# Bias through the PSUM bank, x scaled in VectorE's sum, and conversions spread over the weight units

**Profiler page.** How to read it: one execution, slowest core, us unless ns; L and a number is a source line. 1 busy time by engine, 2 the same in 40 slices (tenths; PEclk the granted TensorE clock), 3 DMA queues, 4 the chain that set the end, 5 groups by cost and what they waited for, 6 DMA issues and landing times.

```text
span 1476.3 us, 20470 instructions; the slowest of 8 cores (1466.3 to 1476.3 us)
## 1 busy us (share of the span) xinstructions
PE 1383.0 (94%) x6930; PEld 639.7 (43%) x6930; DVE 728.0 (49%) x1230; ACT 437.6 (30%) x732; POOL 479.1 (32%) x264
## 2 busy tenths in 40 slices
PE   1899999997999999999999999999989989988996
PEld 1444444443444444444444444444434434434443
DVE  5566432751364265156236426515545555565554
ACT  3555433213232322322323232232213222222211
POOL 1005254553352535253525253525042012121200
PEclk9999999998999999999999999999999989999998
DMA  9921147999632314132313231412496123413012
GB/s 257 238 77 50 23 75 100 121 132 129 90 58 58 58 29 86 30 57 47 69 29 61 54 57 30 86 30 57 162 315 236 58 104 125 172 57 114 30 58 86
DMA packets 34196, 136.77 MB, mean 93 GB/s; under 512 B 4272, under 2 KB 12592, under 8 KB 26928
## 3 DMA queue, kind: packets, MB, share of 16 engines
q0 software_dynamic: 14272, 54.70, 24.4%
q1 hardware_dynamic: 19824, 80.77, 15.8%
HBM read 164.97 MB, written 37.75 MB: 137 GB/s over the span
## 4 chain that ended last, share of the span: by engine, by line
PE 79%; DVE 8%; DMA 5%; issue 4%; ACT 1%; POOL 1%; SPq 1%; DVEq 0%; ACTq 0%; POOLq 0%
PE ps L460 49%; PE ps L516 13%; PE ps L447 7%; PE ps L563 3%; PE ps L546 3%; DMA gt<-mid 2%; DMA tsum<-x 2%; DVE mid L763 2%; DVE bst L726 1%; DMA ring<-x 1%; PE ps L430 1%; DVE tmp L847 1%; PE ps L529 1%; DVE mid L859 1%; DVE g L941 1%
## 5 line engine op out<-in xcount | busy, mean ns | idle before, releaser
L460 PE MATMUL ps<-xn,ring 128*128 128x512 bf16 x2240 | 508.1, 380 | 13.7 <-ACT tmp L651 13.0
L460 PE MATMUL ps<-tsum,ring 128*128 128x512 bf16 x1680 | 387.1, 380 | 4.7 <-POOL ring L375 2.5
L847 DVE TENSOR_TENSOR tmp<-tmp,ps 128x512 f32<-128x512 f32 x210 | 143.6, 686 | 438.1 <-PE ps L460 437.0
L460 PEld LDWEIGHTS ps<-xn,ring 128*128 128x128 bf16 x2240 | 218.5, 98 | 282.3 <-issue 22.5
L460 PEld LDWEIGHTS ps<-tsum,ring 128*128 128x128 bf16 x1680 | 164.3, 98 | 205.9 <-issue 10.3
L651 ACT ACTIVATE tmp<-ps 128x512 f32<-128x512 f32 x210 | 124.4, 595 | 371.1 <-PE ps L460 370.1
L367 POOL DMA_DIRECT2D ring<-wp x70 | 38.7, 556 | 486.6 <-PE ps L460 446.4
L447 PE MATMUL ps<-xn,ring 128*128 128x512 bf16 x640 | 142.4, 382 | 2.8 <-ACT xn L595 2.7
L419 POOL TENSOR_TENSOR ring<-ring 128x2048 f32<-128x2048 f32 x10 | 45.1, 4513 | 169.8 <-ACT ring L680 169.8
L859 DVE TENSOR_TENSOR mid<-mid,tmp 128x512 bf16<-128x512 bf16 x84 | 92.2, 1098 | 14.5 <-DVE tmp L847 14.5
L447 PEld LDWEIGHTS ps<-xn,ring 128*128 128x128 bf16 x640 | 62.2, 98 | 77.4 <-issue 6.7
(11 more groups left out here) (107 smaller groups left out, 1091.9 us busy)
## 6 DMA issues: line engine op xcount, KB each, us to landing
ring<-wp POOLq DMA_DIRECT2D x80, 512.0 KB, 8.4
tsum<-x SPq DMA_DIRECT2D x16, 1024.0 KB, 10.6
ring<-x SPq DMA_DIRECT2D x10, 1024.0 KB, 6.3
out<-ring SPq DMA_DIRECT2D x10, 1024.0 KB, 4.3
gt<-mid SPq DMA_DIRECT2D x64, 128.0 KB, 2.7
wob<-wo POOLq DMA_DIRECT2D x16, 512.0 KB, 23.3
tmp<-x SPq DMA_DIRECT2D x6, 1024.0 KB, 14.0
xn<-wob SPq DMA_DIRECT2D x12, 512.0 KB, 15.5
```

What stands on the lines that cost most here:

```text
L460: mm = e.matmul(ps[bank][:, :], wpart(s, fixed[p])[:, k * 128:(k + 1) * 128], moving[p][h][:, k * 512:(k + 1) * 512], start=(first and k = ...
L847: e.tensor_tensor(dst, dst, ps[bank][:, :], ALU.add).then_inc(d_add, 1)
```

**Starting point.**

| What | Value |
|---|---|
| Time, median of 3 | 1477.94 us (1477.67 to 1478.81) |
| The profiled execution: time, span of its slowest core | 1477.97 us, 1476.3 us |
| Spans of the 8 cores | 1466.3 to 1476.3 us |
| Busy: TensorE, VectorE, ScalarE, GpSimd | 94%, 49%, 30%, 32% |
| Sixteen matmuls of 512 columns at full granted clock | 3.62 us |
| ScalarE's copy of one 128x512 bank (L651), mean | 595 ns |
| GpSimd's bias sum (L419), mean | 4513 ns |
| L941 (VectorE, 128x32), median and longest of 16 | 301 ns, 4497 ns |
| VectorE idle before L897: for TensorE, for GpSimd (x in ring) | 61.9 us, 14.2 us |
| Granted clock, 1180 to 1200 us and 1300 to 1320 us | 0.66, 0.83 |

**Task.**

```python
x1 = _layernorm(x)                       # input of the first layer
xn = _rmsnorm(x1, rms_w, EPS)
out_gate = silu(xn @ Wga.T) * (xn @ Wgb.T)
f = sigmoid(xn @ Wf.T + Wf_b)
z = (xn @ Wz.T) * sigmoid(xn @ Wzg.T)
h = _linear_scan(bf16(f), bf16(z))       # h_t = f_t * h_(t-1) + z_t
y = (bf16(out_gate) * h) @ Wout.T + Wout_b
x = x + (y + x1)                         # the residual: x + layernorm(x) + y
h = _layernorm(x)                        # second layer: 32 experts of rank 16
g = softmax(h @ Wr.T) on the 2 largest scores, normalised to 1
out = V-product of (g * (h @ U))
x = x + out * (0.9 + 0.2 * (g @ sigmoid(attr @ Wa[0])))
```

**Change tried.** Step R and GpSimd's bias sum are taken out. ScalarE now writes the output bias plus the layer norm's offset into the PSUM bank ahead of each W product (step B), the product accumulates on it, and VectorE's sum computes x * scale + bank in one instruction; it waits for the load of x itself. The ring has four banks: G's transpose shares bank 4 with the scores, and bank 5 joins the ring. The conversions of wo (16 pieces), u and v (now four pieces each) are issued one piece per weight unit, for units 1 to 24, instead of four pieces in each of units 1 to 4 and u and v whole in unit 5.

```diff
 def tail_order():
-        steps.append(((-1, c) if c < 4 else (max([4 * c - 4] + [u + 2 for u in used[c - XSLOT:c - XSLOT + 1] if c >= XSLOT]), -2),
-                      ("R", c, 0)))
...
+    users = []
+    for key, step in sorted(steps):
+        if step[0] == "W":
+            r = len(users)
+            if r < WB:
+                steps.append(((-1, r), ("B",) + step[1:]))
+            else:
+                at, kind, k = users[r - WB]
+                steps.append(((at + 1, 0.5) if kind == "W" else (at, 4.5 + 0.1 * k), ("B",) + step[1:]))
+            users.append((key[0], "W", 0))
+        elif step[0] == "V":
+            users += [(key[0], "V", k) for k in range(ND)]
...
-    wbanks = (1, 2, 0)
-    WB = len(wbanks)
+    wbanks = (5, 1, 2, 0)
...
 # GpSimd
-                if 1 <= u < 1 + ND:
-                    for j in range(4):
-                        w = slice(j * 4 * 512, (j + 1) * 4 * 512)
-                        e.dma_start(out=wob_h[(u - 1) * 128:u * 128, w], in_=wo_h[(u - 1) * 128:u * 128, w]).then_inc(l_wob, 16)
-                elif u == 1 + ND:
-                    e.dma_start(out=ub_h[:, :], in_=u_h[:, :]).then_inc(l_ub, 16)
-                    e.dma_start(out=vb_h[:, :], in_=v_h[:, :]).then_inc(l_vb, 16)
-            e.wait_ge(l_bout, 16)
-            for c in range(NC):
-                e.wait_ge(a_res, c + 1)
-                e.tensor_tensor(X[c % XSLOT], X[c % XSLOT], bout, ALU.add).then_inc(g_res, 1)
+                if 1 <= u < 17:
+                    n, j = divmod(u - 1, 4)
+                    w = slice(j * 4 * 512, (j + 1) * 4 * 512)
+                    e.dma_start(out=wob_h[n * 128:(n + 1) * 128, w], in_=wo_h[n * 128:(n + 1) * 128, w]).then_inc(l_wob, 16)
+                elif 17 <= u < 21:
+                    w = slice((u - 17) * 2048, (u - 16) * 2048)
+                    e.dma_start(out=ub_h[:, w], in_=u_h[:, w]).then_inc(l_ub, 16)
+                elif 21 <= u < 25:
+                    w = slice((u - 21) * 2048, (u - 20) * 2048)
+                    e.dma_start(out=vb_h[:, w], in_=v_h[:, w]).then_inc(l_vb, 16)
...
 # TensorE, step W (waits of the first banks left out)
-                    if r >= WB:
-                        e.wait_ge(d_ring, r - WB + 1)
...
+                    e.wait_ge(a_pre, pre_at[(c, n)])
...
-                                      start=(k == 0), stop=(k == KD - 1))
+                                      start=False, stop=(k == KD - 1), skip_group_check=True)
...
 # TensorE, steps H and G
+                    if products:
+                        e.wait_ge(a_gt, products)
...
+                    e.wait_ge(a_sc, scores)
...
-                        mm = e.transpose(psb[5][:, k * 128:(k + 1) * 128], gu[c % 2][:, k * 128:(k + 1) * 128], idbf[:])
+                        mm = e.transpose(psb[4][:, k * 128:(k + 1) * 128], gu[c % 2][:, k * 128:(k + 1) * 128], idbf[:])
...
 # ScalarE
-                if kind == "R":
-                    x = X[c % XSLOT]
-                    e.wait_ge(l_X[c % XSLOT], 16 * (c // XSLOT + 1))
-                    e.activation(x, x, AF.Identity, bias=qq[:, 2 * c:2 * c + 1], scale=pp[:, c:c + 1]).then_inc(a_res, 1)
+                if kind == "B":
+                    r = ring_at[("W", c, n)] - 1
+                    if r >= WB:
+                        e.wait_ge(d_ring, r - WB + 1)
...
+                    e.activation(ps[wbanks[r % WB]][:, :], bout[:, n * 512:(n + 1) * 512], AF.Identity,
+                                 bias=qq[:, 2 * c:2 * c + 1]).then_inc(a_pre, 1)
...
 # VectorE, step W
                     if n == 0:
-                        e.wait_ge(g_res, c + 1)
-                    e.tensor_tensor(xs, xs, ps[wbanks[r % WB]][:, :], ALU.add).then_inc(d_ring, 1)
+                        e.wait_ge(l_X[c % XSLOT], 16 * (c // XSLOT + 1))
+                    e.scalar_tensor_tensor(xs, xs, pp[:, c:c + 1], ps[wbanks[r % WB]][:, :], ALU.mult, ALU.add).then_inc(d_ring, 1)
```

More of the change, by code:

```diff
@@ L28 @@
 XSLOT = 6
+WB = 4
 SLOTS = 3
@@ L54, in tail_order @@
     steps = [((i, 0), ("W", c, n)) for i, (c, n) in enumerate(w)]
-    used = []
+    last = -2
     for c in range(NC):
-        at = max(w.index((c, ND - 1)) + 2, used[-1] - 3 if used else 0)
-        used.append(at + 5)
-        steps.append(((-1, c) if c < 4 else (max([4 * c - 4] + [u + 2 for u in used[c - XSLOT:c - XSLOT + 1] if c >= XSLOT]), -2),
-                      ("R", c, 0)))
+        at = max(w.index((c, ND - 1)) + 2, last + 2)
+        last = at
         steps += [((at - 1, -1), ("N", c, 0)), ((at, 1), ("T", c, 0)), ((at + 1, 2), ("H", c, 0)),
                   ((at + 4, 3), ("G", c, 0)), ((at + 5, 4), ("V", c, 0))]
+    users = []
[10 more added lines that the diff above has]
+            users += [(key[0], "V", k) for k in range(ND)]
     return [s for _, s in sorted(steps)]
@@ L204, in build_program @@
         sem, ("p_aw", "p_t1", "p_proj", "p_prod", "p_w", "p_t2", "p_sc", "p_hu", "p_g", "p_v"))
-    a_aw, a_ln, a_xn, a_ev1, a_grp, a_copy, a_fn, a_res, a_r2, a_h2, a_t2, a_sc, a_exp, a_gt, a_step = map(
-        sem, ("a_aw", "a_ln", "a_xn", "a_ev1", "a_grp", "a_copy", "a_fn", "a_res", "a_r2", "a_h2", "a_t2", "a_sc", "a_exp",
+    a_aw, a_ln, a_xn, a_ev1, a_grp, a_copy, a_fn, a_pre, a_r2, a_h2, a_t2, a_sc, a_exp, a_gt, a_step = map(
+        sem, ("a_aw", "a_ln", "a_xn", "a_ev1", "a_grp", "a_copy", "a_fn", "a_pre", "a_r2", "a_h2", "a_t2", "a_sc", "a_exp",
               "a_gt", "a_step"))
@@ L211, in build_program @@
                   "d_var2", "d_nb2", "d_h2", "d_t2", "d_negm", "d_gu", "d_step"))
-    g_tsum, g_wsum, g_res = sem("g_tsum"), sem("g_wsum"), sem("g_res")
+    g_tsum, g_wsum = sem("g_tsum"), sem("g_wsum")
     grp_at = {g: i + 1 for i, g in enumerate(GROUPS)}
@@ L236, in build_program @@
     w_at = {u: i + 1 for i, u in enumerate(s for s in STEPS if s[0] == "W")}
+    pre_at = {u[1:]: i + 1 for i, u in enumerate(s for s in STEPS if s[0] == "B")}
     def chain_at(c):
@@ L330, in _ @@
             load_X(5)
-            e.wait_ge(l_ub, 16)
+            e.wait_ge(l_ub, 64)
             e.dma_start(out=u_sb, in_=ub_h[:, :]).then_inc(l_u, 16)
@@ L335, in _ @@
             wait_result_read(e, NW - 1, 3)
-            e.wait_ge(l_vb, 16)
+            e.wait_ge(l_vb, 64)
             e.dma_start(out=v_sb, in_=vb_h[:, :]).then_inc(l_v, 16)
@@ L497, in _ @@
                 product(w, P4, bA, False)
-            r = 0
+            r = scores = products = 0
             for kind, c, n in STEPS:
@@ L537, in _ @@
                         e.wait_ge(a_sc, c)
+                    if products:
+                        e.wait_ge(a_gt, products)
+                    scores += 1
                     for k in range(KD):
@@ L552, in _ @@
                         e.wait_ge(a_gt, c)
+                    e.wait_ge(a_sc, scores)
+                    products += 1
                     for k in range(4):
-                        mm = e.transpose(psb[5][:, k * 128:(k + 1) * 128], gu[c % 2][:, k * 128:(k + 1) * 128], idbf[:])
+                        mm = e.transpose(psb[4][:, k * 128:(k + 1) * 128], gu[c % 2][:, k * 128:(k + 1) * 128], idbf[:])
                     mm.then_inc(p_g, 1)
@@ L676, in _ @@
             for kind, c, n in STEPS:
-                if kind == "R":
-                    x = X[c % XSLOT]
-                    e.wait_ge(l_X[c % XSLOT], 16 * (c // XSLOT + 1))
-                    e.activation(x, x, AF.Identity, bias=qq[:, 2 * c:2 * c + 1], scale=pp[:, c:c + 1]).then_inc(a_res, 1)
+                if kind == "B":
+                    r = ring_at[("W", c, n)] - 1
+                    if r >= WB:
+                        e.wait_ge(d_ring, r - WB + 1)
+                    elif r == 0:
+                        e.wait_ge(l_bout, 16)
+                        e.wait_ge(d_add, 3 * (NW - 2) + 1)
+                    elif r == 3:
+                        wait_result_read(e, NW - 1, 4)
+                    else:
+                        e.wait_ge(d_add, 3 * (NW - 1) + (1 if r == 1 else 3))
+                    e.activation(ps[wbanks[r % WB]][:, :], bout[:, n * 512:(n + 1) * 512], AF.Identity,
+                                 bias=qq[:, 2 * c:2 * c + 1]).then_inc(a_pre, 1)
                 elif kind == "N":
@@ L709, in _ @@
                         e.wait_ge(p_v, 4 * c)
-                    e.activation(guT, psb[5][:, 0:ER], AF.Identity).then_inc(a_gt, 1)
+                    e.activation(guT, psb[4][:, 0:ER], AF.Identity).then_inc(a_gt, 1)
         @block.vector
```

**Estimate beforehand.** TensorE sets the time, busy for 94% of the span, so only its waits and the slow matmuls behind them can be won back. 11 + 22 + 9 - 4 = 38 us, so 1440 us, 1431 to 1453 in 8 of 10 cases.

**Effect.** The kernel now needs 2.9% less time.

The changed kernel takes 1435.45 us (1434.73 to 1436.0 in 4 runs) against 1478.38 us of the kernel before on the same chip: a ratio of 0.971, 95% interval 0.9696 to 0.9723, faster by 43 us. In some executions the cores of one die are slower, at a lower granted clock; all times here are of executions without that, which leaves two of the conversions spread alone and one of the sums that nobody waits for.

What follows compares the result with a forecast made beforehand.

Steps and rivals of the forecast that it cites:

- The first half: Early products: issuing one conversion piece per weight unit removes the burst behind TensorE's 9.9 us stop and slow matmuls; about 11 us.
- The second half: TensorE's stops of 7.9 + 5.5 + 4.6 + 4.3 us vanish, 22 us, plus about 9 us of slow matmuls.
- 4 us taken off for prefills and loads: Second half: cost of 64 ScalarE prefills at 0.6 us each, mostly hidden, plus remaining waits for loads; 4 us for both.
- three causes: Second half: GpSimd's 4.5 us sum before VectorE, ScalarE's scaling blocking its queue until x landed, and the collision; all vanish.
- The collision: Second half: a VectorE operation of 0.30 us lasted as long as GpSimd's sum, 4.50 us; this vanishes.
- The slow matmuls: Matmuls behind large TensorE stops run slowly: 1.8 us at the early stop, about 9 us more behind five large ones.
- The strongest way to the other side: Prefill last at every V step and weight product: 16 chunks lose 64 us against 42 won, 1500 us; slower 0.05.

**Why the prediction was right.**

**The outcome.** The forecast was 1440 us, and the kernel came to 1435.5 us from 1478.4. The main cause is GpSimd in the second half: with nothing but its bias sums taken out of the kernel before (the bias is then missing), the time fell to a ratio of 0.9836, about 24 of the 43 us.

**The first half, put at 11 us.** The step was: conversions queued in bursts, stores of gated tiles late behind them, VectorE and ScalarE waiting in turn, TensorE stopped for 9.9 us with slow matmuls behind. Spreading the conversions alone gave a ratio of 0.9919, 12 us. With the change a gated tile's store landed in 2.1 us where it had taken 20.5 in that stretch, and the waits of the early products for ScalarE fell from 13.0 to 5.5 us. The Trainium skill, page "DMA: Bandwidth & Descriptors", section "Issuing engines are not separate DMA queues", says that transfers started by different engines run on the same 16 DMA engines and interleave; this trace agrees: the stores left from another queue than the conversions and still waited, with those engines at least 90% busy in 38 of 40 slices of 240 to 345 us.

**The second half, put at 22 us of stops and 9 us of slow matmuls.** With 4 us taken off for prefills and loads this half was to win 27 us; changed alone it gave 31 (1449.4 from 1480.3). The prediction named three causes without splitting them: GpSimd's sum on the path of x, the same sum holding VectorE operations, and ScalarE's scaling, which waits for x. Without GpSimd's sums, and with three banks and ScalarE's scaling as before, 24 us were won. Moving ScalarE's scaling of two chunks later on top brought the ratio from 0.9836 to 0.9778, 6 to 9 us more: ScalarE had stood 4.1 us before x of chunk 6, with the layer norm of another chunk waiting behind it. After these two nothing was left that the changed second half has over it (0.9785), so the gain does not need the fourth bank and the prefill, by which the changed kernel carries the bias.

**The collision.** That GpSimd's sum holds VectorE operations was read from one operation of 0.30 us that took 4.50 beside it. It was shown by giving GpSimd, in the changed kernel, 16 sums that nobody uses, each started just ahead of a VectorE operation of the routing: this operation of 0.19 us took 3.50, TensorE stopped 13 times, and the time rose to 1499.3 us. The kernel before shows it once more, in the layer norm:

```profile
1177.89 4.49 POOL L419 TENSOR_TENSOR tsum<-tsum,ring 128x2048 f32<-128x2048 f32 x1 [34.90 <-ACT tsum L680]
...
1178.24 4.16 DVE L907 SCALAR_TENSOR_TENSOR sv<-sv 128x1 f32<-128x1 f32 x1 [7.06 <-ACT sv L687]
```

The Trainium skill, page "SBUF — State Buffer", section "Who interferes with whom", states that GpSimd shares a port pair with VectorE, that a VectorE instruction with two SBUF inputs contends with a GpSimd instruction that reads SBUF, and that one in a two-port mode contends with GpSimd, the later one blocking fully. The traces agree in part: held were the routing operation and L907 (4.16 us in place of 0.16), both with two inputs in SBUF, and L941, of which no trace shows whether it ran in a two-port mode; a sum with one input in PSUM (L946), started inside a sum of GpSimd, took 0.69 us as ever. One operation that had begun first was held all the same (L770, 2.70 us in place of 0.43, in the last section); by the starts in the trace this does not fit that the later one blocks, though GpSimd was issuing a DMA just then.

**The slow matmuls.** Behind a stop of 9.9 us sixteen matmuls had taken 5.42 us in place of 3.62, and that 1.8 us was charged for each of six stops, about 11 us. The granted clock from 341.0 to 344.5 us was 0.50, the lower of TensorE's two levels (1.2 and 2.4 GHz), after 9.9 us in which the engine did nothing. TensorE's busy time fell by 11.3 us for the same matmuls, and the granted clock between 1180 and 1200 us rose from 0.66 to 1.00.

**The terms that were mis-sized.** The forecast was a gain of 38 us, and 43 were measured. In the first half the stop of 9.9 us did not go whole: the waits for ScalarE fell by 7.5 us, as 1.1 us stayed at this place and three later waits rose from 0.56 to 1.09. The waits for VectorE, 2.1 us before and 0.4 after, were not in the sum at all and made up for most of it, so that the term of 11 us came out as near as it did partly by luck. The slow matmuls of the second half, put at 9 us, were 11 by the trace before: the V products between the stops ran slowly too, four of them in 1.87 us in place of 0.86, four times over, beside 1.4 to 2.1 us in each of four weight products behind a stop. And of the 4 us set aside for prefills and loads the prefills took little. One costs 683 ns, somewhat over the 0.6 us estimated, but TensorE waited for them only three times, 0.2 us each. The rest went to the first weight product, which on other cores waits for a load: it waited 2.7 us in place of 1.5, and its 64 matmuls took 15.66 us in place of 13.97, about 3 us. Of the 5 us between forecast and measurement these leave about 2, which no single row shows.

**The strongest way to the other side**, a prefill late at every V step and 1500 us, did not come, but it was only about 0.2 us away: in the chunk read from the trace the bank was prefilled at about 1163.95 us and its product began at 1164.12. When the sums that nobody uses held VectorE for 3.5 us per chunk, exactly that chain of first sum, prefill and product stopped TensorE, 3.2 us at most chunks.

**What stays open.** The share of GpSimd's two effects, holding VectorE and lying on the path of x, is not separated: taking out the sums removed both. By the waits of before, the two stops of 4.4 us belong to the first and the 4.3 us at the start to the second. ScalarE's scaling moved later with GpSimd's sums kept was not tried, nor was a fourth bank with everything else as before.

**What to carry to other kernels.**

Before giving GpSimd a side job, look at what VectorE does at that time: small operations that stretch to the length of GpSimd's instruction show in the largest duration of a group, not in its mean rank, and here two of 0.3 us that fell on one cost TensorE 4.4 us each. In an engine that works in program order, put a step that waits for a load only where the load has surely landed, as everything behind it waits as well. Background transfers belong in pieces between the transfers that the critical path needs, since a queue of its own did not protect a small store here (20.5 us against 2.1).

**What the hardware showed that was not expected.**

Whether a sum of GpSimd holds an operation of VectorE hangs on the moment at which the two start. L941 of the kernel before (128x32, in the routing), 16 times in all, was held twice, for 4.50 and 4.47 us, when it began 0.04 and 0.06 us behind a sum of GpSimd. At 1138.24 us it began 0.24 us before one and took its usual 0.30 us, and a batch-norm aggregate of 0.26 us inside another sum was not held at all. So for this operation a fraction of a microsecond tells whether the pair costs anything, which fits that only a few of 16 like chunks were hit in the kernel before. To start first is no safety by itself: in the first half L770 (a product of two 128x512 tiles in SBUF), 0.43 us by itself, began 0.27 us ahead of a sum of GpSimd, which was issuing a DMA at that moment, and lasted 2.70 us.

```profile
1138.24 0.30 DVE L941 TENSOR_SCALAR g<-pm,gv 128x32 f32<-128x32 f32 x1
1138.48 4.52 POOL L419 TENSOR_TENSOR ring<-ring 128x2048 f32<-128x2048 f32 x1 [23.13 <-ACT ring L680]
...
326.25 0.51 POOL L415 DMA_DIRECT2D vb<-v  x1
326.50 2.70 DVE L770 TENSOR_TENSOR mid<-mid 128x512 bf16<-128x512 bf16 x1 [4.14 <-DMA gt<-mid]
326.77 2.14 POOL L373 TENSOR_TENSOR ring<-ring 128x1024 bf16<-128x1024 bf16 x1
```

A stop does not have to be long to cost twice. In the kernel with the sums that nobody uses, sixteen matmuls behind waits of 3.16 us took 5.30 us in place of 3.62, about as much as behind the 9.9 us (5.42); the granted clock from 1175 to 1178 us, behind one such wait, was 0.60. Shorter waits went either way: ahead of the first weight product, 2.45 us left its 64 matmuls at 13.97 us in that kernel, and 2.02 us made them 15.66 in the kernel without bias sums.
